# An EMA and top-2 expert kernel in fp32: some work of its first phase moved to other steps, and gate rows fetched ahead of second-layer weights

## The diff under test

It moves entries of the dense phase's table, splits the job constants into two parts (the first six iotas at step 15, the rest at step 28), and in the sorted phases puts the broadcast of the gate row between the two weight loads of a job from the third job of a phase on.

```diff
--- before.py
+++ after.py
@@ -127,14 +127,14 @@
     "N": (-4, 1, 18, 20, 9, 13, 14, 16), "N copy": (-4, 4, 21, 23, 12, 16, 16, 19),
     "N split": (-4, 6, 22, 24, 13, 17, 21, 20), "N logits": (-4, 7, 24, 25, 14, 18, 20, 21),
     "first gates": ((0, 0, 1, 1), (9, 9, 10, 10), (27, 28, 29, 29)), "first tanh": (3, 12, 31),
-    "first weights": (3, 11, 30), "G": (4, 12, 30, 38), "G copy": (5, 14, 34, 42), "P": (22, 35, 54, 64),
+    "first weights": (3, 11, 30), "G": (4, 12, 30, 38), "G copy": (6, 14, 34, 42), "P": (22, 35, 54, 64),
     "P copy": (25, 40, 57, 67), "P split": (23, 36, 53, 68), "P logits": (26, 37, 57, 69),
     "I": (55, 61, 59, 63), "I copy": (59, 64, 62, 66), "I split": (59, 63, 63, 67), "sorted G": 57,
     "sorted G copy": 60, "gates": (24, 24, 26, 27), "tanh": 28, "weights": 28, "count": 28, "ranks": 27,
-    "places": (31, 32), "pairs": (43, 46), "order": 45, "pick": 48, "jobs": 47, "table": 49,
-    "scatter": (33, 35, 35, 35, 36, 36, 38, 38, 38, 38, 38, 38, 38, 38, 38, 43),
-    "stats": (-4, -4, 5, 6, -1, -1, -1, 3), "rsqrt": (7, 7, 8, 8), "apply": (-4, -4, 14, 15, 12, 13, 13, 13),
-    "row parts": 3, "sort consts": 2, "job consts": 7, "job units": 27, "ema consts": 62,
+    "places": (31, 32), "pairs": (43, 45), "order": 46, "pick": 49, "jobs": 49, "table": 52,
+    "scatter": (33, 35, 36, 37, 37, 37, 38, 38, 38, 38, 38, 38, 39, 41, 41, 43),
+    "stats": (-4, -4, 4, 5, -1, -1, 2, 3), "rsqrt": (5, 6, 7, 7), "apply": (-4, -4, 14, 16, 10, 12, 13, 13),
+    "row parts": 3, "sort consts": 2, "job consts": (15, 28), "job units": 37, "ema consts": 62,
     "combine": (8, 11, 15, 18, 22, 25)}
 LAST_PHASE = {
     "P": (38, 41, 47), "P add": (41, 44, 50), "finish": (42, 45, 51), "idents": 1,
@@ -657,12 +657,12 @@
                 job_w1(j)
                 if job.turn == 0:
                     load_sorted(job.p)
+                if job.turn > 1:
+                    broadcast_gate(j)
                 job_w2(j)
                 if job.turn == 1:
                     gates_out(("G", job.p, 0))
                     broadcast_gate(j - 1)
-                    broadcast_gate(j)
-                if job.turn > 1:
                     broadcast_gate(j)
                 for b in range(B):
                     if j == ADD_AT["A", b] // FC + 3:
@@ -745,17 +745,19 @@
                 pool.iota(out_ap, pattern=pattern, base=base, channel_multiplier=0,
                           allow_small_or_imprecise_dtypes=True).then_inc(table_consts, 1)
 
-            def job_consts():
+            def job_consts(part):
 
                 hi, lo, coef = (job_part(name).rearrange("o p (k c) -> o p k c", k=3) for name in ("hi", "lo", "coef"))
-                for k in range(3):
-                    for dst, base in ((hi, HALF), (lo, 0)) if k == 0 else ((hi, HALF + 1), (lo, HALF)):
-                        if k == 0:
-                            count_up(dst[:, :, k, :].rearrange("o (m e) c -> o m e c", e=E), [[HALF, 2 * NB], [0, E], [0, CLASSES]],
-                                     base)
-                        else:
-                            count_up(dst[:, :, k, :].rearrange("o (m e) c -> o m e c", e=2 * E), [[BLK, NB], [0, 2 * E], [0, CLASSES]],
-                                     base)
+                if part == 0:
+                    for k in range(3):
+                        for dst, base in ((hi, HALF), (lo, 0)) if k == 0 else ((hi, HALF + 1), (lo, HALF)):
+                            if k == 0:
+                                count_up(dst[:, :, k, :].rearrange("o (m e) c -> o m e c", e=E), [[HALF, 2 * NB], [0, E], [0, CLASSES]],
+                                         base)
+                            else:
+                                count_up(dst[:, :, k, :].rearrange("o (m e) c -> o m e c", e=2 * E), [[BLK, NB], [0, 2 * E], [0, CLASSES]],
+                                         base)
+                    return
                 unit = job_part("unit").rearrange("o (m e) k -> o m e k", e=E)
                 count_up(unit[:, :, :, 0], [[0, 2 * NB], [1, E]], 0)
                 count_up(unit[:, :, :, 1], [[1, 2 * NB], [0, E]], 0)
@@ -854,8 +856,9 @@
                     row_parts(1)
                 if DENSE_PHASE["sort consts"] == s:
                     sort_consts()
-                if DENSE_PHASE["job consts"] == s:
-                    job_consts()
+                for part, when in enumerate(DENSE_PHASE["job consts"]):
+                    if when == s:
+                        job_consts(part)
                 if DENSE_PHASE["job units"] == s:
                     job_units()
                 for name, when in S_AT.items():
```

## What the kernel has to compute

```
xn  = (x - mean(x)) / sqrt(var(x) + 1e-5)                  # per token
ema = causal convolution of xn with a two-term exponential kernel per channel
a   = silu(ema + xn * omega)
cur = xn
for r in range(4):                                         # four rounds, one set of experts
    logits = cur @ Wg[r] + bg[r];  top 2 of 4 experts, softmax over the two
    y[e]   = gelu(cur @ W1[e] + b1[e]) @ W2[e] + b2[e]     # 128 -> 512 -> 128
    cur    = cur + sum_e gate[e] * y[e]
out = x + a + cur
```

## The kernel as it stood

| what | us |
|---|---|
| median of three runs | 659.37 |
| the profiled execution's own time | 660.4 |
| its span, first to last instruction | 658.7 |
| PE busy | 607.2 |
| ACT busy | 510.8 |
| DVE busy | 479.8 |
| POOL busy | 399.2 |
| mean granted TensorE clock, share of full | 0.973 |

### Profiler output for the unedited kernel

One profiled execution on the slowest core, in us unless ns is written; L12 is line 12 of the kernel. 1 busy time (PEld: TensorE's weight loads), 2 busy tenths in 40 slices (PEclk: granted clock), 3 DMA queues, 4 the chain that ended last, 5 costly groups with the idle time before them and its releaser, 6 DMA issues.

```text
span 658.7 us, 11330 instructions
## 1 busy us (share of the span) xinstructions
PE 607.2 (92%) x3317; PEld 502.5 (76%) x3317; DVE 479.8 (73%) x1079; ACT 510.8 (78%) x982; POOL 399.2 (61%) x413
## 2 busy tenths in 40 slices
PE   8879998999899999999999999999999899994981
PEld 7658886877788888787888878887888688774871
DVE  6796965589885997669865887578868986772761
ACT  5779686888788878788887879887887788773860
POOL 5766276352884568535864378446868787884053
PEclk9889998999999999999999999999999999996996
DMA  8202023566876889577876797678868887795820
GB/s 236 74 17 63 2 99 102 192 231 216 306 254 230 281 308 322 189 269 281 298 245 244 257 319 255 238 274 316 279 196 276 324 316 237 267 330 182 301 74 28
DMA packets 75355, 146.99 MB, mean 223 GB/s; under 512 B 9447, under 2 KB 39326, under 8 KB 75294
## 3 DMA queue, kind: packets, MB, share of 16 engines
q1 hardware_dynamic: 68996, 134.12, 58.3%
q0 software_dynamic: 5824, 11.87, 5.7%
q10 hardware_dynamic: 474, 0.28, 0.2%
HBM read 37.42 MB, written 12.09 MB: 75 GB/s over the span
## 4 chain that ended last, share of the span: by engine, by line
PE 59%; DVE 14%; POOL 12%; issue 6%; ACT 3%; another core or an unknown queue 2%; SPq 1%; DMA 1%; POOLq 0%; DVEq 0%; ACTq 0%
PE z L1492 9%; PE y L1512 9%; PE z L1498 9%; PE y L1514 8%; PE y L1513 8%; PE z L1495 8%; PE spare L1414 5%; DVE h_lo L1311 4%; POOL sorted_rows L829 4%; POOL out_dram L846 4%; POOL state L815 2%; PE misc L1436 2%; DVE weighted L1236 2%; ACT z L964 2%
## 5 line engine op out<-in xcount | busy, mean ns | idle before, releaser
L1311 DVE TENSOR_TENSOR h_lo<-z,h_hi 128x512 fp32r<-128x512 f32 (+1 forms) x432 | 251.3, 592 | 101.7 <-ACT h_hi L967 76.1
L964 ACT ACTIVATE z<-z,w_job 128x512 f32<-128x512 f32 (+1 forms) x368 | 213.5, 580 | 77.8 <-PE z L1498 64.7
L967 ACT CAST h_hi<-z 128x512 fp32r<-128x512 f32 (+1 forms) x432 | 221.8, 513 | 14.0
L815 POOL TENSOR_TENSOR state<-state,weighted 128x512 f32<-128x512 f32 (+1 forms) x90 | 106.1, 1179 | 93.1 <-DVE weighted L1236 91.8
L1512 PE MATMUL y<-h_hi,w_job 128*128 128x512 f32 (+1 forms) x368 | 134.9, 367 | 20.6 <-issue 11.0
L829 POOL DMA_INDIRECT sorted_rows<-rows,position_i x112 | 120.0, 1072 | 36.7 <-issue 21.5
L1492 PE MATMUL z<-cur_hi,w_job 128*128 128x512 f32 (+2 forms) x368 | 137.6, 374 | 0.9 <-POOL cur_lo L795 0.9
L1513 PE MATMUL y<-h_lo,w_job 128*128 128x512 f32 (+1 forms) x368 | 129.3, 351 | 0.0
L1514 PE MATMUL y<-h_hi,w_job 128*128 128x512 f32 (+1 forms) x368 | 129.1, 351 | 0.0
L1495 PE MATMUL z<-cur_lo,w_job 128*128 128x512 f32 (+2 forms) x368 | 129.1, 351 | 0.0
L1498 PE MATMUL z<-cur_hi,w_job 128*128 128x512 f32 (+2 forms) x368 | 128.9, 350 | 0.0
(11 more groups left out here) (162 smaller groups left out, 787.7 us busy)
## 6 DMA issues: line engine op xcount, KB each, us to landing
w_job<-w_all SPq DMA_DIRECT2D x92, 514.5 KB
w_job<-w_all SPq DMA_DIRECT2D x92, 512.0 KB
gate_bc<-gate_rows SPq DMA_DIRECT2D x71, 256.0 KB
rows<-sorted_rows SPq DMA_DIRECT2D x28, 266.0 KB, 5.4
gate_bc<-gate_rows SPq DMA_DIRECT2D x37, 128.0 KB
x_tok<-in_L_attn_x_dram SPq DMA_DIRECT2D x8, 256.0 KB, 5.6
out_dram<-x_tok SPq DMA_DIRECT2D x8, 256.0 KB, 4.9
sorted_rows<-rows,position_i POOLq DMA_INDIRECT x112
```

The source lines that it names most:

```text
L815: pool.tensor_tensor(state[job.g][:, cols_at], before, weighted[:, j % TR, 0:job.n], ALU.add).then_inc(added, 1)
L964: nc.scalar.activation(zs, zs, ACT.Gelu_apprx_tanh, bias=bias).then_inc(gelu_done, 1)
L967: nc.scalar.copy(h_hi[:, s % ZR, 0:job.n], zs).then_inc(hi_act, 1)
L1311: dve.tensor_tensor(h_lo[:, s % ZR, 0:job.n], zs, hs.bitcast(F32), ALU.subtract).then_inc(lo_done, 1)
```

## Measured

Run time went down by 0.6%.

Measured side by side, ten runs each: after the change 656.55 us median (651.99 to 663.45), before it 659.85 (657.27 to 663.57). The ratio is 0.994, with an interval of 0.9913 to 0.9967: faster, by 4.0 us, give or take 1.8. (A ratio leaves out runs more than 1.5% above the fastest of their kernel, the medians take in all runs.) The forecast was 652.5, a gain of 7. The range, 648 to 657.5, holds the time. So the sign is right and about half of the gain is missing.

What follows compares the result with a forecast made beforehand. PE was taken as the bound, except a DVE and ACT chain in the first 20 steps. 4.8 + 2.6 = 7.4 us gave 653.0 from the profiled 660.4, 652.0 against the median; forecast 652.5, range 648 to 657.5.

Steps and rivals of the forecast that it cites:

- The start, 4.8 us: First 20 steps: less PE idle time and slow clock from moved DVE and ACT work; 4.8 us won, bounds 1.1 to 7.0.
- The iotas beside `apply`, 0.5 us: Step 15: the first six iotas on POOL slow `apply` on DVE; 0.5 us charged against the start's gain.
- Steps 45 to 52, 2.6 us: Moved table entries remove PE's waits for `pairs` and `pick` and part of a slow stretch; 2.6 us, bounds 0.9 to 5.2.
- rival 1: Late z at step 47 sets the pace, start only half won: 4.1 us gained in all, 655.8; chance 0.18.
- The rows for step 55: Sorted rows, issued some 4.2 us later and landing in 5.4, still arrive in time with 4.6 us left; costs nothing.
- So I let all of it reach the end: After step 64 the order is as before, so the whole 7.4 us was taken to reach the kernel's end.
- the prediction's own signs: Sorted phases should stay as long as before; a change in their length would put the cause at the gates.
- The gate's place: Gate row ahead of W2: W2 0.7 us later and gate 0.7 us earlier change nothing, bounds +0.5 and -0.5.
- rival 4: Transposes at step 55: sorted rows come late, PE stands and slows, costing 3.7 us, 663.9; chance 0.04.
- 2: Rival: PE never slows in the first phase, 12.2 us gained, 647.7; chance 0.13.
- 3: Rival: no change that counts, the start's gain spent before step 64; under 3 us, about 658; chance 0.07.
- 5: Rival: W2 behind the gate matters in the last phase's short jobs, eating part of the gain, 655; chance 0.03.

Runs made afterwards that it cites:

- e2: The kernel before with only the start's edits (statistics, rsqrt, apply, gate copy, job constants and units): 0.992, 654.67 us.
- e9: The changed kernel with each last-phase gather made to wait on POOL for its step's h_lo: 0.9883 against the kernel before, 650.79 us.
- e12: A repeat of e4, the kernel before with the gate row ahead of W2: 1.0014, 669.35 us.
- e3: The kernel before with only the job table's entries (pairs, order, pick, jobs, table) and the scatters' moved: 0.9993, 660.62 us.
- e4: The kernel before with only the gate row fetched ahead of W2: 1.0101, 666.15 us.
- e1: The changed kernel again, unedited, for a second profile and ratio against the kernel before: 0.9948, 656.7 us.
- e5: The change without its gate part, start and table edits on the kernel before: 0.995, 662.77 us.
- e10: e9 with every scatter and gather of all phases also waiting on POOL for its step's h_lo: 1.0017 against the kernel before, 670.06 us.
- e11: e9 without the gate part, the gate row fetched behind W2: 0.9822 against the kernel before, 648.28 us.
- e7: The kernel before with the gate row ahead of W2 in the last phase only: 1.0, 663.98 us.
- e8: The kernel before with each last-phase gather made to wait on POOL for its step's h_lo: 0.9909, 657.95 us.

## Review

### Why the prediction was half right

*The start, 4.8 us: right.* End of step 43, mean of seven old against seven new: 101.46 - 97.01 = 4.45 us. At the end of the kernel e2 measures 5.3, give or take 1.9. The single steps came as forecast: first down product 16.07 (15.9), no wait of PE for `apply` at step 9, step 16 at 48.13 (48 to 50). PE's idle time left is 45 - 41.23 = 3.8 us where the sum had 3.05: the wait at step 6 is 0.82 and not 1.75, but step 4 waits 0.68 where it had 0.4, and 0.50 at step 8 and 0.90 at step 13 were not in it. And the clock never falls in the profile after; of the seven profiles with the new start six never have it at 1.2 GHz before 60 us and one has it once (e9, at 33.8), while all seven with the old start have it once or twice. So the sum was 0.75 us short in idle time and charged 1.7 us for a slow stretch that did not come. Against the one profile that it was made from, the gain at step 43 is 5.5 us (102.21 to 96.71), 0.7 more than forecast; against the mean of the seven it is 4.45, because that profile was 0.75 later than the mean. That 4.8 lies so near to 4.45 is partly luck. At the `copy` ACT stood 2.59 us; now it is 0.97, less but not nothing:

```profile
25.10 0.58 ACT L918 COPY attn<-spare 4x512 f32<-4x512 f32 x1 [0.97 <-PE spare L1417]
```

*The iotas beside `apply`, 0.5 us: right, at 0.6.* DVE's `apply` in the kernel after, and under it POOL's iotas:

```profile
38.36 2.89 DVE L1043 TENSOR_SCALAR rows<-x_tok,mv,rstd 128x128 f32<-128x128 f32 x4
...
41.76 1.50 DVE L1043 TENSOR_SCALAR rows<-x_tok,mv,rstd 128x128 f32<-128x128 f32 x4
...
43.78 1.32 DVE L1043 TENSOR_SCALAR rows<-x_tok,mv,rstd 128x128 f32<-128x128 f32 x4
...
46.88 2.71 DVE L1043 TENSOR_SCALAR rows<-x_tok,mv,rstd 128x128 f32<-128x128 f32 x4
```

```profile
37.83 1.31 POOL L817 TENSOR_TENSOR state<-state,weighted 128x512 f32<-128x512 f32 x1 [3.63 <-DVE weighted L1239]
39.09 1.30 POOL L797 TENSOR_TENSOR cur_lo<-xn_T,cur_hi 128x512 fp32r<-128x512 f32 x1
40.33 4.11 POOL L745 IOTA state<- 1x192 f32 x6
...
46.44 1.30 POOL L817 TENSOR_TENSOR state<-state,weighted 128x512 f32<-128x512 f32 x1 [2.00 <-DVE weighted L1239]
```

Four such instructions took 1.10 us in the kernel before at 47.86, where POOL stood still. Beside the iotas (40.33 to 44.44) they take 1.50 and 1.32, so 0.4 + 0.2 = 0.6 us in all; beside POOL's tensor_tensor they take 2.89 and 2.71, as much as the 3.07 of the earlier trace rows. The Trainium skill (SBUF — State Buffer, "Who interferes with whom") has whoever starts first hold the shared ports; the trace agrees beside POOL's additions and splits, and beside the iotas only in direction. An iota takes 0.69 us (4.11 for six); had each of four `apply` instructions waited for one to end, as the prediction read the rule, they would have taken some 2.7 us, and they took 1.50. So the additions and splits of POOL are the costly neighbours, the iotas much less. The instruction of `rsqrt` that took 682 ns, now away from the constants, takes 180; but one of its tensor_tensors, 0.18 us elsewhere, now starts 0.01 us after a split of POOL (29.16, 1.28 us long) and ends 0.04 us after it:

```profile
29.17 1.31 DVE L1020 TENSOR_TENSOR pre<-pre 128x24 f32<-128x24 f32 x1
```

*Steps 45 to 52, 2.6 us: there at the place, but not the table's alone, and nothing at the end.* From 43 to 52 the six profiles with old start and old table take 16.45 us in the mean (14.5 to 17.7), the seven with the new table 14.51, and never more than 14.70: 1.9 us, inside the bounds. But six of these seven have the new start too, and e2, with the new start and the old table, also takes 14.55. What has gone in all eight is the stretch at 1.2 GHz at about 111 us, which four of the six with old start and old table have, and with it the wait for `pairs`, which only two of the six have (before and e12). So either part alone takes the stretch away, as far as one profile each (e2, e3) can show it where two of the six are without it anyway. And e3 alone shows at the end 0.9993, nothing that a run can tell, and its steps up to 64 are no shorter than those of e4, which has the old table. The late z is untouched, as rival 1 had it: the wait of 0.9 to 1.4 us that PE keeps in these eight profiles comes with it. That it eats most of the table's gain, as rival 1 also had it, is not so.

*The rows for step 55: right, but closer than I said.* I had 10.0 us between issue and use, of which the later table would take 4.2 and the landing 5.4. The issue is now 4.5 us ahead of the use, less than the median landing, and PE still does not wait: steps 52 to 64 take 20.2 us in all fourteen profiles. I had counted three steps; the issue has moved by nearly four, from between the down products of steps 48 and 49 to between those of 52 and 53.

*"So I let all of it reach the end": this step failed.* At step 64 the six profiles with old start and table stand at 138.23 in the mean, the six with both new at 131.84: 6.4 us of the 7.4 are there. At the end 4.0 (first comparison), 3.4 (e1), 3.3 (e5, no gate part) and 5.3 (e2, start alone) are left; about 2 to 3 us seem to go between step 64 and the end, though each figure has an interval of some 2 us and the start and table on top of the pacing gave 5.8. By the prediction's own signs, sorted phases of another length would put the cause at the gates; but they differ by 10 us between profiles of the same order, so one pair of profiles can't show that sign. Two things are candidates and neither is shown. The gate's place, which I had at nothing with bounds of 0.5, makes about 3 us in the weighted mean of five comparisons that lie between 0 and 6.7 (e4's 6.7 did not come again), so the bounds were probably too narrow. The traces give a hint: leaving out e10, from step 64 to 376 PE waits 3.0 to 6.3 us at the transposes (L1414 before) in the six profiles with the gate ahead in these phases, and 1.2 to 5.0 us in the seven others, 5.0 against 2.7 in the mean, and these phases take 431.5 against 430.4 us. And the sorted phases themselves: with the new start they took 431.6 us in the mean of six profiles and with the old start 430.3 in the mean of seven, a difference of 1.3 in numbers that vary by 10. Where a difference of 6.6 us between two profiles of one kernel (after and e1) comes from can partly be seen: in the profile after, PE runs at the lower clock for 10.24 us from 526.9 on, in that of e1 it does not. The z's of three steps there reach ACT 3.2, 6.6 and 8.5 us after PE's recorded end (523.01, 528.03 and 531.01), beside up to five scatters in a row. The profiles of e10 (168.6 and 247.1) and of e11 (321.7) have such places too.

*The base.* The forecast was made against one profiled execution. That one was the slowest of seven at step 64 (140.12; mean of its kind 138.23), and its sorted phases were the shortest of all (425.98; the others from 426.9 on). Its total, 660.4, was ordinary, and so hid both. The absolute time that the sum gives for step 64, 140.12 - 7.4 = 132.7, was 0.9 too high; the gain of 7.4 was 1.0 too high, for 6.4 were there to be won over an ordinary execution. So the base made the gain 1.9 us too large, and 0.9 of this was made good by the kernel after being quicker than the sum, which is luck. Of the 3.4 us that are missing at the end (7.4 - 4.0) the base thus explains 1.0 and leaves 2.4 to the part behind step 64. One trace could not show it, but it could warn: the three stretches at the lower clock, of whose 4.8 us I counted 2.1 as won, are something that an execution may have or not.

*Slips in the sums.* The start's lower bound, 10.0 - 3.05 - 1.0 - 3.1 - 1.5, is 1.35 and not 1.1, and rival 4's time, 3.7 us on the 659.9 that the sum starts from, is 663.6 and not 663.9. Neither bears on the forecast.

*Rivals.* 1 gave 655.8, next to the measured 656.55, by a mechanism that was not there: the start was won whole. 2 had the clock right for the first phase. 3, 4 and 5 did not happen, 5 perhaps in part; e7 puts the gate's cost in the last phase at 0, give or take 2.6.

### What to carry to other kernels

A gain in an early stage should be priced against several executions where the stage has stretches of low clock or late signals: one profile can be ordinary in total and unusual in each half. Cut the traces of all experiments at the same few marks, and a table of differences shows in fourteen rows what medians of whole runs can't. And a queue that nothing holds back (here the gathers of the last phase) is worth one wait: the 6 us of e8 came from a line, more than the 4.0 us of the whole change that was under study, and the two add up within their intervals (e11, 648.28 us).

### What the runs showed of the hardware

In some places z reaches ACT 1.6 to 12 us after PE's recorded end of it: 3.0 us at 104.87 above, and in the last phase of the kernel before three steps on end, by 3.8, 6.2 and 10.4 us:

```profile
595.59 0.45 ACT L964 ACTIVATE z<-z,w_job 128x256 f32<-128x256 f32 x1 [3.45 <-PE z L1498]
...
599.15 0.45 ACT L964 ACTIVATE z<-z,w_job 128x256 f32<-128x256 f32 x1 [2.71 <-PE z L1498]
...
604.11 0.45 ACT L964 ACTIVATE z<-z,w_job 128x256 f32<-128x256 f32 x1 [4.11 <-remote]
```

Putting gaps between the gathers removes two of the three (e8). The fourteen profiles together show how it goes with POOL's queue. Below, each of the 6,048 z's is counted by what POOL runs in the 1.5 us around PE's recorded end of it (0.5 before to 1 after); late means that ACT, free, still stands 1.5 us or more after that end.

| on POOL around the end of z | z's | late |
|---|---|---|
| no indirect DMA | 2898 | 0 |
| the first or second of a row of them | 1672 | 3 |
| the third or fourth | 865 | 19 |
| the fifth or a later one | 613 | 79 |

So no z is late without indirect DMAs beside it, and the share grows with the length of the row, but even beside long rows seven of eight are in time: a row alone is not enough, and what else it takes is open. Such a wait can cost twice: PE stands, and then runs at 1.2 GHz, as in the kernel before from 599.2 on for 10.2 us; after the wait of 1.19 us at 106.54 it did not fall. An exchange of two DMA issues on one queue, with 12 us of room behind both, changed one comparison by 1.0% and its repetition by 0.1%, with intervals of 0.4% each, on the same chip; the kernel before itself had a median of 660.58 us in the first session and 667.21 in the second. Such an interval does not cover what changes from one session to the next.
